# Cross-attention block on eight cores: one fp32 pass over the scores, by keys, with the maxima taken afterwards

## The chip, the cores and the metric

One Trainium2 chip, all eight cores, each with its own four of the 32 samples; no core talks to another. The metric is the device time of the slowest core in microseconds (us). Engines: TensorE (PE, and PEld for its weight loads), VectorE (DVE), ScalarE (ACT), GpSimd (POOL), and SyncE (SP), which issues the DMAs.

## The reference

Multi-head cross-attention with a residual and a layer norm, fp32: 32 samples of 56 queries (`x`), 1500 keys (`ctx_4096`), width 512, 32 heads of 16, a mask over the keys. A masked key's score is minus infinity.

```python
Q = (x @ Wq.T + bq);  K = (ctx @ Wk.T + bk);  V = (ctx @ Wv.T + bv)      # 32 heads of 16
scores = einsum('blhd,bvhd->bhlv', Q, K) / sqrt(16);  masked keys = -inf
attn = softmax(scores, axis=-1)
ctx = einsum('bhlv,bvhd->blhd', attn, V)
y = x + ctx @ Wo.T + bo;  out = layernorm(y) * ln_g + ln_b
```

## The kernel before

A core's work is cut into T = 16 turns, t = 4b + g: sample b of its four, and group g of eight heads (128 of the 512 columns of K). A group is four blocks j of 32 rows, each a pair of heads; a unit u = 4t + j is one pair. The 1500 keys are twelve chunks c of 125. PW = 112 is two heads by 56 queries.

In a turn, PE projects K for the turn (`project_k`, three parts of 500 keys) and a quarter of V (`project_v`, 24 steps of one chunk by 256 columns by a quarter of the contraction); each product of inputs split into high and low parts (fp32r) is three matmuls (hi.hi, hi.lo, lo.hi). `ps_k` and `ps_v`, one bank each, take the six parts of K and V in turn. ScalarE writes K's high part out of PSUM (`evict_k_hi`, L713), VectorE its low part (`evict_k_lo`, L922), and SP copies both into `kk` (L287 to L289), where one pair's 32 rows stand three times (96 rows), beside a row for the mask.

Every pair's scores are computed twice. `score_rows` (L424) has queries on the partitions and 1500 keys in three banks; VectorE takes each row's maximum (`row_max`, L930, L932, L934); `turn_max` (L430) turns the maximum into rows that become three more rows of the queries (`evict_max`, L737). `score_keys` (L446) then has keys on the partitions, 112 queries as columns, twelve matmuls for a pair, the mask and the maximum already inside the product. ScalarE takes the exponential from PSUM into `p_ring` (`exps`, L746, four chunks at once). `times_v` (L467, fp32) sums values times weights over the twelve chunks, four blocks of 32 output rows, 112 columns; VectorE sums each pair's exponentials over its chunks (`chunk_sum`, L942), and `denominators` (L475) sums those over the keys. `normalise` (L956 to L966) divides, picks each head's half and adds V's bias.

The order on each engine is written out by hand. PE's loop (L588 to L623) lays the four pairs of turn t-1 between the pieces of `project_k` and `project_v` of turn t, and runs `times_v` of turn t-2. The splits of the next sample's six pieces of 250 keys (`split_hi` on ScalarE, L705; `split_lo` on GpSimd, L1103) lie in the turns with g = 3 and the next one; `raw` holds three pieces, so pieces 3 to 5 are loaded once 0 to 2 are split. After the last turn come the output product (`out_product`), the residual and the layer norm.

## Time and profile before

| | |
|---|---|
| median of 3 runs (all of them) | 480.46 us (480.25, 480.46, 481.31) |
| the profiled execution's span, slowest core | 479.3 us; all cores 476.1 to 479.3 us |
| PE / PEld busy | 460.4 us (96%) / 418.1 us (87%) |
| DVE / ACT / POOL busy | 354.5 us (74%) / 210.5 us (44%) / 88.6 us (18%) |
| granted TensorE clock | 0.998 of 2.4 GHz over the span |
| DMA | 57.48 MB, of which 18.28 MB read from HBM |

The page gives busy time as a union of an engine's instructions; a matmul's record lasts longer than its place in the stream, so rates are read from the distance between starts. An fp32 matmul (neither operand fp32r) leaves two records and two weight loads, an fp32r one leaves one of each. Times of a timeline count from the span's start.

### The profile page before, as it was taken

To read this page: it belongs to the slowest core of one execution; us is meant where nothing else is said; L and a number is where in the kernel's file an instruction comes from. 1 tells how busy PE (TensorE), PEld (TensorE's weight loads), DVE (VectorE), ACT (ScalarE), POOL (GpSimd) and SP (SyncE) were. 2 spreads that over 40 slices of the span, in tenths; PEclk is the share of its full clock that TensorE was granted. 3 is DMA by queue.
4 is the path that set the end of the run, shared out by engine and by line. 5 is a ranking of instruction groups with operands and counts; after the bars stand their busy time and mean duration, and the time that the engine had idled before them with its cause. 6 is when DMAs were issued, how large, how long until landed. Compare 5 with 4: busy or idle time off the path is not lost. (4 is left out here: it accounts for less than half of the span.)

```text
span 479.3 us, 10927 instructions; the slowest of 8 cores (476.1 to 479.3 us)
## 1 busy us (share of the span) xinstructions
PE 460.4 (96%) x4613; PEld 418.1 (87%) x4613; DVE 354.5 (74%) x405; ACT 210.5 (44%) x404; POOL 88.6 (18%) x67
## 2 busy tenths in 40 slices
PE   1899999999999999999999999999999999999995
PEld 1697989989898998989899898989999798998983
DVE  2554797768777876787787678767867777786975
ACT  3544443465534334455534433355544334344543
POOL 5303000053200000033400000024500000000773
PEclk9999999999999999999999999999999999999999
DMA  7968443538264651558344561637525762442701
GB/s 189 294 176 232 99 98 81 114 97 202 55 131 93 184 114 25 122 120 209 71 101 99 163 129 34 145 75 203 123 61 119 189 147 49 98 98 57 159 3 40
DMA packets 20481, 57.48 MB, mean 120 GB/s; under 512 B 9352, under 2 KB 9480, under 8 KB 20176
## 3 DMA queue, kind: packets, MB, share of 16 engines
q1 hardware_dynamic: 20432, 56.78, 50.5%
q8 instruction: 37, 0.61, 0.5%
q14 instruction: 12, 0.10, 0.1%
HBM read 18.28 MB, written 0.46 MB: 39 GB/s over the span
## 5 line engine op out<-in xcount | busy, mean ns | idle before, releaser
L942 DVE TENSOR_REDUCE p_sum_sb<-p_ring_sb 125x112 f32<-125x1344 f32 x60 | 154.8, 2581 | 58.7 <-ACT p_ring_sb L746 57.4
L930 DVE TENSOR_REDUCE ps_rows<-ps_rows 112x1 f32<-112x1500 f32 x64 | 110.3, 1723 | 12.0 <-PE ps_rows L424 11.8
L746 ACT ACTIVATE p_ring_sb<-ps_keys 125x448 f32<-125x448 f32 x191 | 97.1, 543 | 37.3 <-PE ps_keys L446 35.8
L446 PEld LDWEIGHTS ps_keys<-qt_sb,kk_sb 99*125 99x125 f32 x764 | 97.6, 188 | 5.3 <-ACT p_ring_sb L746 0.4
L446 PE MATMUL ps_keys<-qt_sb,kk_sb 99*125 99x112 f32 x764 | 98.8, 265 | 0.3 <-ACT p_ring_sb L746 0.3
L404 PE MATMUL ps_v<-wv_hi_sb,c_hi_sb 128*125 128x256 f32 x248 | 70.7, 285 | 0.0
L406 PE MATMUL ps_v<-wv_hi_sb,c_lo_sb 128*125 128x256 f32 x248 | 69.8, 281 | 0.0
L405 PE MATMUL ps_v<-wv_lo_sb,c_hi_sb 128*125 128x256 f32 x248 | 69.6, 281 | 0.0
L1115 POOL TENSOR_TENSOR qt_sb<-q_sb,const_sb 96x448 fp32r<-96x448 f32 x16 | 14.9, 931 | 293.2 <-PE ps_keys L446 278.3
L424 PE MATMUL ps_rows<-kk_sb,qt_sb 97*112 97x500 f32 x192 | 56.9, 404 | 0.0
L1103 POOL TENSOR_TENSOR c_lo_sb<-raw_sb,c_hi_sb 128x1000 fp32r<-128x1000 f32 x19 | 40.9, 2154 | 60.6 <-ACT c_hi_sb L705 60.6
L380 PE MATMUL ps_k<-c_hi_sb,wk_hi_sb 128*128 128x500 f32 x120 | 48.6, 405 | 1.5 <-DVE k_lo_sb L922 1.5
L404 PEld LDWEIGHTS ps_v<-wv_hi_sb,c_hi_sb 128*125 128x125 f32 x248 | 46.1, 186 | 1.0
L405 PEld LDWEIGHTS ps_v<-wv_lo_sb,c_hi_sb 128*125 128x125 f32 x248 | 46.2, 186 | 0.7
L381 PE MATMUL ps_k<-c_lo_sb,wk_hi_sb 128*128 128x500 f32 x120 | 46.6, 388 | 0.0
L382 PE MATMUL ps_k<-c_hi_sb,wk_lo_sb 128*128 128x500 f32 x120 | 46.4, 386 | 0.0
L406 PEld LDWEIGHTS ps_v<-wv_hi_sb,c_lo_sb 128*125 128x125 f32 x248 | 46.0, 186 | 0.0
L731 ACT COPY v_sb_sb<-ps_v 125x512 f32<-125x512 f32 x31 | 18.2, 587 | 59.2 <-PE ps_v L406 59.2
L713 ACT ACTIVATE k_hi_sb<-ps_k,const_sb 128x500 fp32r<-128x500 f32 x31 | 21.0, 678 | 50.7 <-DMA kk_sb<-k_hi_sb 31.1
L737 ACT CAST qt_sb<-ps_rows 3x112 fp32r<-3x112 f32 x64 | 15.4, 241 | 61.7 <-PE ps_rows L430 61.0
L467 PEld LDWEIGHTS ps_o<-p_ring_sb,v_sb_sb 125*32 125x32 f32 x1536 | 36.4, 110 | 5.3 <-issue 4.8
L467 PE MATMUL ps_o<-p_ring_sb,v_sb_sb 125*32 125x112 f32 x1536 | 40.5, 260 | 0.0
(125 smaller groups left out, 672.3 us busy)
## 6 DMA issues: line engine op xcount, KB each, us to landing
kk_sb<-k_hi_sb SPq DMA_DIRECT2D x128, 187.5 KB, 3.3
kk_sb<-k_lo_sb SPq DMA_DIRECT2D x64, 187.5 KB, 3.1
raw_sb<-ctxT SPq DMA_DIRECT2D x21, 500.0 KB, 5.9
v_sb_sb<-ctxT SPq DMA_DIRECT2D x3, 500.0 KB, 11.7
p_ring_sb<-wvT SPq DMA_DIRECT2D x2, 512.0 KB, 12.8
p_ring_sb<-wqT SPq DMA_DIRECT2D x1, 1024.0 KB, 14.7
wo_out_sb<-woT SPq DMA_DIRECT2D x1, 1024.0 KB, 7.8
q_sb<-q_nat_sb SPq DMA_DIRECT2D x36, 28.0 KB, 1.9
```

The costliest lines, as they stand in the source:

```text
L380: nc.tensor.matmul(bank, wk_hi[:, g, k], c_hi[:, k, keys], start=(k == 0), stop=False)
L381: nc.tensor.matmul(bank, wk_hi[:, g, k], c_lo[:, k, keys], start=False, stop=False)
L382: mm = nc.tensor.matmul(bank, wk_lo[:, g, k], c_hi[:, k, keys], start=False, stop=(k == KT - 1))
L404: nc.tensor.matmul(bank, hi, wv_hi[:, h, k], start=(k == 0), stop=False)
L405: nc.tensor.matmul(bank, hi, wv_lo[:, h, k], start=False, stop=False)
L406: mm = nc.tensor.matmul(bank, lo, wv_hi[:, h, k], start=False, stop=(k == KT - 1))
L424: mm = nc.tensor.matmul(ps_rows[0:PW, c, 0:SQ], q, kk[0:KR + 1, j, c * SQ:(c + 1) * SQ], start=True, stop=True)
L446: mm = nc.tensor.matmul(key_bank(n)[0:SC, c * PW:(c + 1) * PW], kk[0:KR + 3, j, at:at + SC], q, start=True, stop=True)
L467: nc.tensor.matmul(ps_o[32 * j:32 * j + 32, 0:PW], v_sb[0:SC, c, at:at + 32], p_ring[0:SC, (t * NJ + j) % NPR, c], start=(c == 0), stop=(c ...
L746: nc.scalar.activation(p_ring[0:SC, u % NPR, i * SH:(i + 1) * SH], key_bank(n)[0:SC, 0:SH * PW].rearrange("p (c n) -> p c n", c=SH), ACT.E ...
L930: nc.vector.tensor_reduce(m, ps_rows[0:PW, :, 0:SQ], AX.XY, ALU.max).then_inc(raw_max_ready, 1)
L942: nc.vector.tensor_reduce(p_sum[0:SC, t % 2, j], p_ring[0:SC, u % NPR].rearrange("p c n -> p n c"), AX.X, ALU.add).then_inc(sum_ready, 1)
```

## The change

The three steps `score_rows`, `turn_max`, `score_keys` and all copies into `kk` go. K stays whole in fp32 (`k_sb`), written once by ScalarE. `score` multiplies, by keys, a pair's 32 rows of K (125 keys as the stationary operand) with 112 query columns, in fp32, block j at rows 32j into its own bank `ps_keys[j]`; ScalarE copies the raw scores into `p_ring` (now two turns deep). VectorE adds the mask and takes the running maximum over the twelve chunks (`chunk_top`), PE transposes the 125 by 112 maxima of each block (`turn_top`), VectorE reduces over the keys and spreads the result on a diagonal (`row_top`), a product with ones (`spread_top`) gives every key's partition the maxima, and VectorE adds the mask and subtracts them chunk by chunk (`shift`). ScalarE takes the exponential in place in SBUF. Each pair's values stand with 16 columns of ones between them (set once by GpSimd), so that `times_v`, now a head at a time with 56 columns, gives numerators and denominators at once; `chunk_sum` and `denominators` go, and `normalise` first gathers and swaps the denominators. `times_v` now trails by one turn.

```diff
+        p_ring = sb("p_ring", [P, 2, NJ, NCH, PW])
+        v_sb = sb("v_sb", [P, NCH, NPAIR, VW])
...
+        ps_keys = [psum(f"ps_keys{j}", [P, 512]) for j in range(NJ)]
+        ps_m = psum("ps_m", [P, 512])
-        m_raw = ps_rows[:, 0, 504:506]
...
-            def load_keys(t, j):
...
-                sp.dma_start(kk[0:32, j].bitcast(F32), k_hi[rows].bitcast(F32)).then_inc(kk_loaded[j], 16)
-                sp.dma_start(kk[32:64, j].bitcast(F32), k_lo[rows].bitcast(F32)).then_inc(kk_loaded[j], 16)
-                sp.dma_start(kk[64:96, j].bitcast(F32), k_hi[rows].bitcast(F32)).then_inc(kk_loaded[j], 16)
...
-            def score_rows(u):
...
-                for c in range(NQ):
-                    mm = nc.tensor.matmul(ps_rows[0:PW, c, 0:SQ], q, kk[0:KR + 1, j, c * SQ:(c + 1) * SQ],
-                                          start=True, stop=True)
-                mm.then_inc(rows_done, 1)
-            def turn_max(u):
-                pe.wait_ge(max_ready, u + 1)
-                nc.tensor.matmul(ps_rows[0:3, 0, 0:PW], m3[0:PW, u % 2], ident_r[0:PW],
-                                 start=True, stop=True).then_inc(max_turned, 1)
-            def score_keys(u, i):
...
-                    mm = nc.tensor.matmul(key_bank(n)[0:SC, c * PW:(c + 1) * PW], kk[0:KR + 3, j, at:at + SC], q,
-                                          start=True, stop=True)
...
+            def score(t, i):
+                b, g = divmod(t, NG)
+                pe.wait_ge(k_ready, t * NQ + i + 1)
+                if t == 0 and i == 0:
+                    pe.wait_ge(q_ready, 2 * NG)
+                if t or i:
+                    pe.wait_ge(scores_ready, NJ * (t * NQ + i))
                 for c in range(SH):
+                    key = i * SQ + c * SC
+                    for low, high in ((0, PC),):
+                        for j in range(NJ):
+                            rows = slice(32 * j, 32 * j + 32)
+                            mm = nc.tensor.matmul(
+                                ps_keys[j][low:high, c * PW:(c + 1) * PW], k_sb[rows, key + low:key + high],
+                                q_sb[rows, g, b].rearrange("p h l -> p (h l)"),
+                                start=True, stop=True, skip_group_check=True)
                 mm.then_inc(keys_done, 1)
...
+            def turn_top(t):
+                pe.wait_ge(top_ready, NCH * (t + 1))
+                if t:
+                    pe.wait_ge(shifted, NCH * t)
+                for j in range(NJ):
+                    mm = nc.tensor.transpose(ps_m[0:PW, j * SC:(j + 1) * SC], top[0:SC, j], ident[0:SC, 0:SC])
+                mm.then_inc(top_turned, 1)
+            def spread_top(t):
+                pe.wait_ge(diag_ready, t + 1)
+                nc.tensor.matmul(ps_m[0:SC, 0:NJ * PW], ones[0:PW, :],
+                                 diag[0:PW].rearrange("p j n -> p (j n)"),
+                                 start=True, stop=True).then_inc(spread_done, 1)
...
+                for c in chunks:
+                    if c % SH == 0:
+                        pe.wait_ge(exp_done, t * NQ + c // SH + 1)
+                    for h in range(2):
+                        for j in range(NJ):
+                            mm = nc.tensor.matmul(
+                                ps_o[32 * j:32 * j + 32, h * L:(h + 1) * L],
+                                v_sb[0:SC, c, g * NJ + j, HD * h:HD * h + 32],
+                                p_ring[0:SC, t % 2, j, c, h * L:(h + 1) * L],
+                                start=(c == 0 and h == 0), stop=(c == NCH - 1), skip_group_check=True)
...
+            for t in range(LAST):
+                score(t, 0)
+                project_k(t + 1, 0)
+                score(t, 1)
+                project_k(t + 1, 1)
+                if t:
+                    times_v(t - 1)
+                score(t, 2)
+                project_k(t + 1, 2)
+                project_v(t + 1, 0, 10)
+                turn_top(t)
+                project_v(t + 1, 10, 16)
+                spread_top(t)
+                project_v(t + 1, 16, 24)
...
+            def evict_scores(t, i):
+                act.wait_ge(keys_done, t * NQ + i + 1)
+                if t >= 2:
+                    act.wait_ge(pv_done, t - 1)
+                for j in range(NJ):
+                    nc.scalar.copy(p_ring[0:SC, t % 2, j, i * SH:(i + 1) * SH],
+                                   ps_keys[j][0:SC, 0:SH * PW].rearrange("p (c n) -> p c n", c=SH)).then_inc(
+                                       scores_ready, 1)
+            def exps(t, i):
+                act.wait_ge(shifted, t * NCH + (i + 1) * SH)
+                some = scores(t, slice(i * SH, (i + 1) * SH)).rearrange("p j c n -> p j (c n)")
+                nc.scalar.activation(some, some, ACT.Exp).then_inc(exp_done, 1)
...
+            for t in range(LAST):
+                b, g = divmod(t + 1, NG)
                 ahead = g == NG - 1 and b < B - 1
...
+                evict_scores(t, 0)
+                if t:
+                    exps(t - 1, 1)
+                evict_k(t + 1, 0)
+                if t:
+                    exps(t - 1, 2)
+                evict_scores(t, 1)
+                if g == 0 and b:
                     split_hi(b, 5)
...
                 if ahead:
                     split_hi(b + 1, 0)
...
+                evict_k(t + 1, 1)
                 if ahead:
                     split_hi(b + 1, 1)
...
+                evict_scores(t, 2)
                 if ahead:
                     split_hi(b + 1, 2)
...
+                evict_k(t + 1, 2)
+                if t == LAST - 1:
+                    split_wo_hi(0)
+                    split_att_hi(slice(0, NG), slice(0, TR), 2 * NG)
+                    split_wo_hi(1)
+                evict_v(t + 1, 0)
                 if ahead:
                     split_hi(b + 1, 3)
...
+                if t == LAST - 1:
+                    split_wo_hi(2)
+                    split_wo_hi(3)
+                evict_v(t + 1, 1)
                 if ahead:
                     split_hi(b + 1, 4)
...
+                exps(t, 0)
+                evict_v(t + 1, 2)
...
+            def chunk_top(t, c):
+                if c % SH == 0:
+                    dve.wait_ge(scores_ready, NJ * (t * NQ + c // SH + 1))
+                if t or c:
+                    dve.wait_ge(top_ready, t * NCH + c)
+                best = top[0:SC]
+                if c == 0:
+                    nc.vector.tensor_scalar(best, scores(t, c), mask_of(t, c), FLOOR, ALU.add, ALU.max).then_inc(
+                        top_ready, 1)
+                else:
+                    nc.vector.scalar_tensor_tensor(out=best, in0=scores(t, c), scalar=mask_of(t, c), in1=best,
+                                                   op0=ALU.add, op1=ALU.max).then_inc(top_ready, 1)
+            def row_top(t):
+                dve.wait_ge(top_turned, t + 1)
+                nc.vector.tensor_reduce(top_row[0:PW, :], ps_m[0:PW, 0:NJ * SC].rearrange("p (j n) -> p j n", j=NJ),
+                                        AX.X, ALU.max).then_inc(top_row_ready, 1)
+                dve.wait_ge(top_row_ready, t + 1)
+                nc.vector.tensor_tensor(diag[0:PW], ident[0:PW, 0:PW].unsqueeze(1).to_broadcast([PW, NJ, PW]),
+                                        top_row[0:PW, :].unsqueeze(2).to_broadcast([PW, NJ, PW]),
+                                        ALU.mult).then_inc(diag_ready, 1)
...
+            def shift(t, c):
+                if c == 0:
+                    dve.wait_ge(spread_done, t + 1)
                 nc.vector.scalar_tensor_tensor(
+                    out=scores(t, c), in0=scores(t, c), scalar=mask_of(t, c),
+                    in1=ps_m[0:SC, 0:NJ * PW].rearrange("p (j n) -> p j n", j=NJ),
+                    op0=ALU.add, op1=ALU.subtract).then_inc(shifted, 1)
...
-            def row_max(u):
...
-                nc.vector.tensor_reduce(m, ps_rows[0:PW, :, 0:SQ], AX.XY, ALU.max).then_inc(raw_max_ready, 1)
...
-            def chunk_sum(u):
...
-                nc.vector.tensor_reduce(p_sum[0:SC, t % 2, j], p_ring[0:SC, u % NPR].rearrange("p c n -> p n c"),
-                                        AX.X, ALU.add).then_inc(sum_ready, 1)
...
-                nc.vector.reciprocal(o_rec[:, :], ps_o[:, PW:PW + L]).then_inc(rec_ready, 1)
+                nc.vector.tensor_scalar(o_swap[:, 0], ps_o[:, 0:L], odd_mask, None, ALU.mult).then_inc(
+                    den_odd_ready, 1)
+                dve.wait_ge(den_odd_ready, t + 1)
+                nc.vector.scalar_tensor_tensor(
+                    out=o_swap[:, 1], in0=ps_o[:, L:PW], scalar=even_mask, in1=o_swap[:, 0],
+                    op0=ALU.mult, op1=ALU.add).then_inc(den_ready, 1)
+                dve.wait_ge(den_ready, t + 1)
+                nc.vector.stream_shuffle(o_swap[:, 2], o_swap[:, 1], SWAP).then_inc(den_swapped, 1)
+                dve.wait_ge(den_swapped, t + 1)
+                nc.vector.reciprocal(o_rec[:, :], o_swap[:, 2]).then_inc(rec_ready, 1)
...
+            for t in range(T):
+                for c in range(2 * SH):
+                    chunk_top(t, c)
+                if t:
+                    normalise(t - 1)
+                for c in range(2 * SH, NCH):
+                    chunk_top(t, c)
+                row_top(t)
+                for c in range(NCH):
+                    shift(t, c)
...
```

## Rows read from the trace of the kernel before

**Rows 1.** The page: busy time of each engine, and the granted clock by slices
```profile
PE 460.4 (96%) x4613; PEld 418.1 (87%) x4613; DVE 354.5 (74%) x405; ACT 210.5 (44%) x404; POOL 88.6 (18%) x67
PEclk9999999999999999999999999999999999999999
```

**Rows 2.** Timeline of PE, one turn (start us, length us, engine, line, operation, count)
```profile
202.09 0.55 PE L446 MATMUL ps_keys<-qt_sb,kk_sb 99*125 99x112 f32 x4
...
202.53 0.45 PE L380 MATMUL ps_k<-c_hi_sb,wk_hi_sb 128*128 128x500 f32 x1
...
203.95 0.98 PE L446 MATMUL ps_keys<-qt_sb,kk_sb 99*125 99x112 f32 x8
...
205.49 0.39 PE L380 MATMUL ps_k<-c_hi_sb,wk_hi_sb 128*128 128x500 f32 x1
...
209.57 0.54 PE L446 MATMUL ps_keys<-qt_sb,kk_sb 99*125 99x112 f32 x4
...
214.39 2.51 PE L467 MATMUL ps_o<-p_ring_sb,v_sb_sb 125*32 125x112 f32 x96
216.72 0.42 PE L475 MATMUL ps_o<-p_sum_sb,ones_sb 125*32 125x56 f32 x16
217.06 0.64 PE L446 MATMUL ps_keys<-qt_sb,kk_sb 99*125 99x112 f32 x4
...
219.92 0.28 PE L404 MATMUL ps_v<-wv_hi_sb,c_hi_sb 128*125 128x256 f32 x1
...
223.47 0.54 PE L446 MATMUL ps_keys<-qt_sb,kk_sb 99*125 99x112 f32 x4
...
230.20 0.45 PE L380 MATMUL ps_k<-c_hi_sb,wk_hi_sb 128*128 128x500 f32 x1
```

**Rows 3.** Timeline of PE at the end of the first turn; chain of work near the end
```profile
36.83 0.39 PE L380 MATMUL ps_k<-c_hi_sb,wk_hi_sb 128*128 128x500 f32 x1
...
474.00 0.71 DVE stats_sb L1055
```

**Rows 4.** Timelines of PE and PEld elsewhere: an fp32 product, and loads of 125 columns
```profile
27.93 4.70 PE L362 MATMUL ps_rows<-p_ring_sb 128*128 128x224 f32 x24
...
440.74 0.96 PEld L446 LDWEIGHTS ps_keys<-qt_sb,kk_sb 99*125 99x125 f32 x8
```

**Rows 5.** Groups by line: line, engine, operation, tiles, shapes, count | busy us, mean ns | idle
```profile
L930 DVE TENSOR_REDUCE ps_rows<-ps_rows 112x1 f32<-112x1500 f32 x64 | 110.3, 1723 | 12.0 <-PE ps_rows L424 11.8
L705 ACT CAST c_hi_sb<-raw_sb 128x1000 fp32r<-128x1000 f32 x21 | 21.5, 1025 | 3.6 <-DMA raw_sb<-ctxT 3.6
L922 DVE SCALAR_TENSOR_TENSOR k_lo_sb<-ps_k,const_sb,k_hi_sb 128x500 fp32r<-128x500 f32 x31 | 22.6, 730 | 2.4 <-ACT k_hi_sb L713 2.3
L754 ACT CAST wk_hi_sb<-wo_out_sb 128x512 fp32r<-128x512 f32 x4 | 2.4, 627 | 0.0
L915 DVE TENSOR_TENSOR c_lo_sb<-raw_sb,c_hi_sb 128x1000 fp32r<-128x1000 f32 x2 | 2.4, 1201 | 1.4 <-ACT c_hi_sb L705 1.4
L1004 DVE TENSOR_TENSOR q_nat_sb<-att_sb,q_nat_sb 128x224 fp32r<-128x224 f32 x4 | 1.3, 384 | 0.0
```

**Rows 6.** Timeline of DVE and ACT, a normalise and two exponentials
```profile
439.71 0.51 DVE L956 RECIPROCAL o_rec_sb<-ps_o 128x56 f32<-128x56 f32 x1 [0.65 <-PE ps_o L475]
...
440.25 0.28 DVE L958 SCALAR_TENSOR_TENSOR o_odd_sb<-ps_o,const_sb,o_rec_sb 128x56 f32<-128x56 f32 x1
...
440.44 0.28 DVE L961 SCALAR_TENSOR_TENSOR ps_o<-ps_o,const_sb,o_rec_sb 128x56 f32<-128x56 f32 x1
...
440.82 0.28 DVE L966 SCALAR_TENSOR_TENSOR att_sb<-ps_o,const_sb,o_odd_sb 128x56 f32<-128x56 f32 x1
...
441.50 0.98 ACT L746 ACTIVATE p_ring_sb<-ps_keys 125x448 f32<-125x448 f32 x2 [0.40 <-PE ps_keys L446]
```

**Rows 7.** Timeline of POOL and DVE where both split pieces of the context
```profile
20.74 2.15 POOL L1103 TENSOR_TENSOR c_lo_sb<-v_sb_sb,c_hi_sb 128x1000 fp32r<-128x1000 f32 x1 [5.05 <-ACT c_hi_sb L705]
...
22.19 1.77 DVE L915 TENSOR_TENSOR c_lo_sb<-v_sb_sb,c_hi_sb 128x1000 fp32r<-128x1000 f32 x1 [0.17 <-ACT c_hi_sb L705]
```

More of the change, by code:

```diff
@@ L31 @@
 PW = 2 * L
-HW = NJ * PW
 NX = B * L
@@ L458, in times_v @@
+            def times_v(t, chunks=range(NCH)):
+                g = t % NG
+                if chunks[0] == 0:
                     if t:
@@ L473, in add_sums @@
-            def add_sums(j, sums, first=True, last=True):
-                for h in range(2):
-                    mm = nc.tensor.matmul(
-                        ps_o[32 * j:32 * j + 32, PW:PW + L], ones[0:SC, h], sums[:, h * L:(h + 1) * L],
-                        start=(first and h == 0), stop=(last and h == 1), skip_group_check=True)
-                return mm
-            def denominators(t):
-                pe.wait_ge(sum_ready, (t + 1) * NJ)
-                for j in range(NJ):
-                    mm = add_sums(j, p_sum[0:SC, t % 2, j])
-                mm.then_inc(pv_done, 1)
@@ L551, in _ @@
             pe.wait_ge(consts_set, 1)
-            pe.wait_ge(ident_ready, 1)
-            project_k(1, 0)
-            score_rows(0)
-            project_k(1, 1)
-            turn_max(0)
-            project_k(1, 2, range(0, 2))
-            score_keys(0, 0)
-            score_keys(0, 1)
-            score_rows(1)
-            project_k(1, 2, range(2, 4))
-            project_v(1, 0, 3)
-            score_keys(0, 2)
-            turn_max(1)
-            project_v(1, 3, 5)
-            score_keys(1, 0)
@@ L668, in _ @@
+            score(LAST, 0)
             out_product(0, 0)
-            score_keys(u + 1, 0)
-            score_keys(u + 1, 1)
-            score_rows(u + 2)
+            out_product(0, 1)
+            score(LAST, 1)
             times_v(LAST - 1)
-            denominators(LAST - 1)
-            score_keys(u + 1, 2)
-            turn_max(u + 2)
-            out_product(0, 1)
-            score_keys(u + 2, 0)
-            score_keys(u + 2, 1)
-            score_rows(u + 3)
+            score(LAST, 2)
@@ L682, in _ @@
             out_product(1, 0)
-            score_keys(u + 2, 2)
-            turn_max(u + 3)
             out_product(1, 1)
-            for i in range(NSH):
-                score_keys(u + 3, i)
-            times_v(LAST, 0)
-            times_v(LAST, 1)
-            last_denominators_first()
-            times_v(LAST, 2)
-            last_denominators_rest()
+            turn_top(LAST)
+            spread_top(LAST)
             add_residual()
             out_product(1, 2)
+            times_v(LAST)
             out_product(1, 3)
@@ L889, in _ @@
             split_att_hi(2, slice(TR, NX), T - 1)
-            evict_max(u + 3)
-            exps(u + 2, C)
-            exps(u + 3, AB)
-            exps(u + 3, C)
+            for i in range(NQ):
+                exps(LAST, i)
             act.wait_ge(consts_set, 1)
```

621 lines of the change are left out of this document (101 added, 520 removed).

## The prediction

> **What bounds the kernel now.** The page comes first: PE is busy 96% of the span and its clock stays at full speed in all forty slices, while VectorE has a quarter and ScalarE more than half of the span free [rows 1]. Busy time alone could hide waiting, so the second view is PE's timeline over one turn. From one `project_k` to the same place a turn later it is 202.53 to 230.20, 27.67 us, and the stages stand back to back [rows 2]. Worked out by distances between starts: a pair's four plus eight `score_keys`, its `turn_max` and its `score_rows` take 0.44 and 1.54 us, so the four pairs 7.9; 18 matmuls of `project_k` take 4.08, 0.227 each, so 36 of them 8.2; 30 of `project_v` take 3.55, 0.118 each, so 72 of them 8.5; `times_v` takes 2.33 and the denominators 0.34. That is 27.3, and 0.4 goes at the seams. So each turn costs what PE issues, and sixteen turns are 443 of 479 us. The rest is 36.8 us until the first turn's values are through, and the last 5.3 us from the layer norm's statistics to the end [rows 3].
>
> **What goes, and what stays on PE.** `score_rows`, `turn_max`, `score_keys` and the denominators go: 8.2 us a turn. `project_k` and `project_v` stay, 16.7 us. With `load_keys` 192 copies between SBUF regions leave SP's queue, and the loads of the context pass nothing any more; no PE wait in the steady turns was theirs, so this is costed at nothing. VectorE loses `chunk_sum`, `row_max` and `evict_k_lo`.
>
> **What comes on PE.** Four terms a turn.
>
> (1) `score`: 48 fp32 matmuls of 32 rows, 125 stationary columns, 112 moving ones. An fp32 matmul leaves two records, and each streams its columns twice: 24 records of 224 columns in 4.70 us is about 0.19 each, against 448 columns at 2.4 GHz, 0.187 [rows 4]. So one of the 96 records streams for 0.093 us and needs a load of 125 columns; eight such loads come about 0.11 us apart [rows 4]. No row shows four blocks of 32 rows at once. The nearest are the four blocks of 32 output columns in `times_v`: 96 records of 112 columns in 2.33 us, 0.024 each, a quarter of the 0.093 that one streams [rows 2]; they run four abreast. Ends: four abreast, 24 rounds of 0.11, 2.6 us; one after the other, 96 loads of 0.11, 10.6 us. I take 2.6, as the column blocks are the same use of the array turned round, plus 0.3 for entering and leaving each of the three stretches (an estimate from the 0.4 at today's seams): 3.5 us, 1.2 a stretch.
>
> (2) `times_v`: 192 records of 56 columns. The denominators have this very shape, and their 16 take at most 0.34 us, 0.021 each, seam included; streamed four abreast they would need 0.012 [rows 2]. Ends: 2.2 us, and 4.7 at the 0.024 of today's records. I take 0.014, near the stream, since a seam is paid once: 2.7 us.
>
> (3) `turn_top`: four transposes of 125 columns. By an fp32 product's rows 4 x 2 x 0.19 x 125/224 is 0.85; if one pass does, a quarter of it. I take 0.6. (4) `spread_top`: two records of 448 columns, 2 x 0.19 x 2 = 0.8 us [rows 4].
>
> PE's sum is 16.7 + 3.5 + 2.7 + 0.6 + 0.8 = 24.3 us a turn, against 27.3.
>
> **What hides behind it.** ScalarE: an `evict_scores` is four copies of 448 columns, and two such operations take 0.98 us now, so 1.9 [rows 6]; an `exps` of 1792 columns from SBUF, with 627 ns at 512 and 1025 at 1000 columns, is 1.7 [rows 5]; an `evict_k` and an `evict_v` 0.7 each. Three of each a turn and 1.5 splits of 1.03 make 16.6 us. VectorE: a `chunk_top` reads two SBUF tensors of 448 columns; 384 ns at 224 and 1201 at 1000 give 0.62, and 0.04 from one to the next that waits for it, 0.66 [rows 5, 6]. A `shift` reads PSUM: 730 ns at 500 columns and 280 at 56 give 0.68, and neighbours that don't wait start 0.09 sooner than that (0.19 instead of 0.28), 0.60 [rows 5, 6]. `row_top` is a reduction of 500 columns (1723 ns at 1500, so 0.68) and a product of 448, 1.4 in all. `normalise` takes 1.4 now, and three more operations of 0.28 make it 2.3 [rows 6]. Sum: 7.8 + 7.2 + 1.4 + 2.3 = 18.7 us. Both engines have room; what counts is the order.
>
> **The chain through a turn**, from the end of `spread_top` at 0. VectorE has four `shift`s done at 2.5, ScalarE then does `exps(t,0)` to 4.2, `evict_v` to 4.9, `evict_scores(t+1,0)` to 6.8. PE has by then done the last eight steps of V, `score(t+1,0)` and a part of K: 2.85 + 1.2 + 2.7 = 6.75. Its wait for the evicted banks in `score(t+1,1)` costs next to nothing, but there is nothing to spare. Behind it, queued on PE: score 1.2, K 2.7, `times_v` 2.7 (its last `exps` is through at 10.9, PE comes at 10.8), score 1.2, K 2.7, ten steps of V 3.55: `turn_top` at 20.95. For it, VectorE must be through: the second `evict_scores` ends at 12.8 (behind two `exps` and an `evict_k`), four `chunk_top`s to 15.4, `normalise` to 17.7, the last four to 20.4. Slack half a microsecond. Then 0.6, six steps of V 2.1 (over `row_top`), 0.8 and some 0.2 until the result is readable: 24.65. With today's unlisted 0.4, 25.05 us a turn.
>
> **At a change of sample** two things add. K's last part needs piece 5 split: ScalarE comes to it at 12.8, GpSimd's half ends at 16.0, and PE would have started at 14.7, so 1.5. And VectorE's operations on two SBUF tensors slow down beside GpSimd's splits: one that should take 1.20 took 1.77 next to a split that covered 0.7 us of it [rows 7]; three or four of five splits fall on `chunk_top`s, 2.1. Together 3.6, three times: 11.
>
> **The sum.** 36.8 to the first `score`; first turn (no `times_v`, VectorE's chain last) 20; fifteen turns at 25.05, 375.8, less 1.4 as the last has no projections; 11; from the last `spread_top` twelve `shift`s 7.3, `exps` 1.7, a third of `times_v` 1.1, `normalise` 2.3 and an fp32 product 1.0, 13.4; the end 5.3. That is 460.9 as a span, and the median stands 1.1 above the span now: **462 us**. It breaks even where a turn costs 26.3, only 1.2 more.
>
> **Rivals.** *A: the row blocks do not run abreast.* Then `score` is 10.6 + 0.9, a turn some 7.5 longer, 565 us; slower. It decides from a `score` of 4.7 us a turn on. For it: no row shows such blocks. Against it: the column blocks do, in the same fp32.
>
> *B: a block's load does not hide behind its own stream.* Rounds of 0.11 + 0.093 instead of 0.11: 4.9 instead of 2.6, a turn 1.9 longer, less at the changes of sample, 483 us. Against it: in `project_v` a load of 125 columns (0.11) and 256 streamed (0.107) come every 0.118 [rows 2, 4]. The Trainium skill, "TensorE: Matmul & The Clock Gate", Part 3 (The mechanism), says that a load overlaps running matmuls only where the row group differs, which is this rival; by that rule the score would be 4.9, and `project_v`'s spacing here does not agree with it.
>
> *C: narrow records don't come faster than today's 0.024.* Then `times_v` is 4.7, 2.0 more a turn, 485 us. Against it: sixteen of the shape within 0.34. The same page of the Trainium skill, Part 1 ("Wait — 56ns, not 53.3ns?"), puts a floor of about 25 ns between starts however narrow the matmul; by it `times_v` would be 192 x 0.025, 4.8. The denominators, at 0.021 or less, are below that floor.
>
> *D: VectorE decides.* If its new operations take 15% more than scaled, the half microsecond is gone: eight `chunk_top`s 0.7 and `normalise` 0.3 more, four `shift`s 0.4 at the head, less 0.5, so 0.9 a turn, 478 us.
>
> **How the numbers follow.** Forecast 0.52, own range 447 to 474; A 0.15; B 0.10; C 0.09; D 0.14. The forecast and most of D (0.09) are faster, B and C mostly slower but with 0.04 faster between them, A slower: faster 0.65, within 0.2% (about what a measurement can tell from no change) 0.03, slower 0.32. The range reaches over D, B and C and leaves out A and a little at each end: 445 to 500.
>
> **What would show it.** Records of `score` in clusters of four with a round of about 0.11 us, a stretch of 1.2 us; `times_v` 2.7 us a turn; turns of about 25 us and 28 at a change of sample; PE's waits small, and put down to ScalarE's evictions before the second `score`. Records of `score` 0.1 us apart one by one would be A, rounds of 0.2 B, `times_v` near 4.7 C, and long PE waits for VectorE ahead of `turn_top` D. Beyond these, a lower granted clock would break the sum, since every rate above stands at full clock.

## The result and the profile after

The changed kernel took 472.4 us (median of three runs, 470.8 to 474.8), beside 480.9 us for the kernel before on the same chip: a ratio of 0.984, 95% interval 0.980 to 0.987. So it is faster, by 8.5 us where 18.5 were forecast (480.5 to 462). In some runs, one of this kernel among them, cores of one die were granted a lower clock than the others and the time was some per cent longer; such runs are left out, which leaves `spread` two runs and `shift128` and `nopool` one each.

The profiled execution took 474.8 us with a span of 473.0 on the slowest core, core 4; the eight cores lie between 464.4 and 473.0. The page of the kernel after, its busy times, the granted clock in 40 slices, the queue that carries instructions, and four groups (line, engine, operation, tiles, count | busy us, mean ns | idle before, and what ended it):

```profile
PE 419.6 (89%) x6489; PEld 362.7 (77%) x6489; DVE 336.1 (71%) x573; ACT 256.3 (54%) x426; POOL 65.1 (14%) x38
...
PEclk9999999998999998989999999999999999999856
...
q8 instruction: 51, 0.84, 0.7%
...
L644 DVE SCALAR_TENSOR_TENSOR top_sb<-p_ring_sb,mask_bias_sb,top_sb 125x448 f32<-125x448 f32 x176 | 141.5, 804 | 45.0 <-ACT p_ring_sb L508 39.9
L659 DVE SCALAR_TENSOR_TENSOR p_ring_sb<-p_ring_sb,mask_bias_sb,ps_m 125x448 f32<-125x448 f32 x192 | 115.0, 675 | 25.4 <-PE ps_m L364 25.4
L515 ACT ACTIVATE p_ring_sb<-p_ring_sb 125x1792 f32<-125x1792 f32 x48 | 82.9, 1730 | 50.1 <-DVE p_ring_sb L659 50.1
L508 ACT COPY p_ring_sb<-ps_keys 125x448 f32<-125x448 f32 x192 | 89.1, 569 | 38.2 <-PE ps_keys L348 38.1
```

PE fell from the 96% of [rows 1] to 89% of the span, and the clock row has dips, which that of before has not. PE's records rose from 4613 to 6489. L644 is `chunk_top`, L659 `shift`, L515 `exps`, L508 `evict_scores`.

PE's timeline of a turn in which nothing waits, the answer to [rows 2] (start us, length us, engine, line, operation, count; L364 `spread_top`, L348 `score`, L306 `project_k`, L382 `times_v`, L359 `turn_top`):

```profile
245.35 0.92 PE L364 MATMUL ps_m<-diag_sb,ones_sb 112*125 112x448 f32 x2
...
249.06 1.14 PE L348 MATMUL ps_keys<-q_sb_sb,k_sb_sb 32*125 32x112 f32 x32
250.13 0.50 PE L306 MATMUL ps_k<-c_hi_sb,wk_hi_sb 128*128 128x500 f32 x1
...
257.02 2.57 PE L382 MATMUL ps_o<-p_ring_sb,v_sb_sb 125*32 125x56 f32 x192
259.52 1.14 PE L348 MATMUL ps_keys<-q_sb_sb,k_sb_sb 32*125 32x112 f32 x32
...
267.00 0.59 PE L359 MATMUL ps_m<-const_sb,top_sb 125*112 125x125 f32 x4
...
269.56 0.92 PE L364 MATMUL ps_m<-diag_sb,ones_sb 112*125 112x448 f32 x2
```

A stretch of score takes 1.07 us (249.06 to 250.13), `times_v` 2.50, the turn 24.21. That is shorter than the 25.05 forecast: no wait of PE lies in such a turn, and PE's own sum of 24.3, less 0.5 that `score` and `times_v` took less, plus the 0.4 of the seams, is the same 24.2. But only four of fifteen turns are within 0.25 us of that; the others take 25.4 to 30.2. Three views say why. First PE's waits over the span (line, what ended them: us in total, times, longest):

```profile
PE ps_m L359 <- DVE top_sb L644: 9.4, 3, 4.4
PE ps_o L382 <- issue: 8.8, 6, 1.8
PE ps_keys L348 <- issue: 6.1, 4, 2.4
...
PE ps_m L364 <- DVE diag_sb L652: 2.5, 2, 1.4
PE ps_k L306 <- POOL c_lo_sb L772: 1.3, 1, 1.3
```

"issue" is time in which PE waited for nothing that the profile shows. Before had not one such wait over 0.12 us. Ten are here, all in `times_v` or a `score`, nine of them between the first `spread_top` and the last turn, of 0.80 to 2.35 us: 14.25 us together. These are called stalls from here on. One of them in the timeline of PE and PEld, in the middle of a `times_v`, and under it the DMA traffic of the 6 us from 230 in 40 slices:

```profile
230.87 2.02 PEld L382 LDWEIGHTS ps_o<-p_ring_sb,v_sb_sb 125*32 125x32 f32 x158 [0.35 <-issue]
230.87 2.17 PE L382 MATMUL ps_o<-p_ring_sb,v_sb_sb 125*32 125x56 f32 x158
...
234.71 0.68 PE L382 MATMUL ps_o<-p_ring_sb,v_sb_sb 125*32 125x56 f32 x34 [1.68 <-issue]
```

```profile
GB/s 0 0 0 0 0 0 0 0 0 0 0 0 0 0 0 0 109 0 0 0 0 0 0 0 0 0 0 0 0 0 0 0 0 0 0 0 0 0 0 109
DMA packets 2, 0.03 MB, mean 5 GB/s; under 512 B 0, under 2 KB 0, under 8 KB 0
...
q8 instruction: 2, 0.03, 2.2%
```

The first 158 records run at full pace, 0.014 us each, then PE stands for 1.68 us, until 234.71. The only traffic up to then is a packet of 16 KB on the instruction queue, begun at 232.4; the second packet in view begins at 235.9. The page has 51 such packets for 12,978 records of PE and PEld, some 254 a packet, and the page of before had 37 for 9,226. From the packets' times in the trace, for all nine stalls:

| packet landed at (us) | 69.68 | 152.11 | 177.73 | 204.63 | 233.42 | 309.20 | 336.57 | 362.42 | 389.75 |
|---|---|---|---|---|---|---|---|---|---|
| PE goes on | 71.10 | 153.59 | 179.07 | 206.00 | 234.71 | 310.45 | 338.13 | 363.87 | 391.22 |
| later by | 1.42 | 1.48 | 1.34 | 1.37 | 1.29 | 1.25 | 1.55 | 1.45 | 1.47 |

Second, the granted clock, by stretches (stretch: its length, busy us of PE, PEld, DVE, ACT and POOL with counts, then the granted clock, DMA share and GB/s):

```profile
108.80:112.10 3.30, 3.30 (x17) 3.30 (x16) 1.05 (x2) 0.00 (x1) 0.00 (x0) 0.50 0.30 120
177.00:180.40 3.40, 1.89 (x46) 1.58 (x35) 3.18 (x10) 0.35 (x1) 0.00 (x0) 1.00 0.02 5
180.50:183.80 3.30, 3.30 (x9) 2.66 (x8) 2.08 (x4) 1.39 (x4) 0.00 (x0) 0.50 0.00 0
446.70:460.20 13.50, 8.90 (x131) 5.51 (x135) 10.27 (x18) 4.03 (x3) 0.00 (x0) 0.50 0.00 1
```

The clock is at 1.0 while PE stalls (177.56 to 179.07), and behind that at 0.50, the lower of its two levels, though PE is then busy. There are four such stretches in the turns of this core, each behind a stall or a wait. A turn with one, 27.51 us, with its stall of 1.51, is 1.8 longer than 24.2 and the stall make. The fourth row lies in the tail, the stretch from the last turn to the end.

Third, the first change of sample (timeline of POOL's splits, VectorE's `chunk_top`s and PE's `turn_top`):

```profile
97.99 5.05 POOL L772 TENSOR_TENSOR c_lo_sb<-raw_sb,c_hi_sb 128x1000 fp32r<-128x1000 f32 x2
98.55 2.48 DVE L644 SCALAR_TENSOR_TENSOR top_sb<-p_ring_sb,mask_bias_sb,top_sb 125x448 f32<-125x448 f32 x1
...
103.13 4.68 DVE L644 SCALAR_TENSOR_TENSOR top_sb<-p_ring_sb,mask_bias_sb,top_sb 125x448 f32<-125x448 f32 x4
...
107.87 0.64 PE L359 MATMUL ps_m<-const_sb,top_sb 125*112 125x125 f32 x4 [4.36 <-DVE top_sb L644]
```

One `chunk_top` takes 2.48 us there instead of 0.68. Of 176, the 24 that overlap a split of GpSimd take 1.56 us on the mean, the rest 0.68. `shift` takes 0.675 us in both cases.

### The profile page after: what moved, and what is told of

Its sections match the earlier page's. It is cut to its first block, busy times and chain, and to the rows that moved or that the text cites. A ratio compares the mean times of both kernels' runs of the same rounds, so it can differ in the third digit from the quotient of the medians.

```text
span 473.0 us, 14399 instructions; the slowest of 8 cores (464.4 to 473.0 us)
## 1 busy us (share of the span) xinstructions
PE 419.6 (89%) x6489; PEld 362.7 (77%) x6489; DVE 336.1 (71%) x573; ACT 256.3 (54%) x426; POOL 65.1 (14%) x38
## 4 chain that ended last, share of the span: by engine, by line
PE 70%; DVE 12%; ACT 7%; issue 6%; DMA 3%; POOL 1%; SPq 0%; DVEq 0%; ACTq 0%
PE ps_keys L348 8%; PE ps_k L306 6%; PE ps_o L382 6%; DVE top_sb L644 6%; PE ps_k L308 5%; PE ps_k L307 5%; PE ps_v L331 5%; PE ps_v L330 5%; PE ps_v L329 5%; PE ps_k L329 3%; PE ps_k L331 3%; PE ps_k L330 3%; DVE p_ring_sb L659 3%; PE ps_m L364 3%; ACT p_ring_sb L515 3%
## 5 line engine op out<-in xcount | busy, mean ns | idle before, releaser
L644 DVE SCALAR_TENSOR_TENSOR top_sb<-p_ring_sb,mask_bias_sb,top_sb 125x448 f32<-125x448 f32 x176 | 141.5, 804 | 45.0 <-ACT p_ring_sb L508 39.9
L659 DVE SCALAR_TENSOR_TENSOR p_ring_sb<-p_ring_sb,mask_bias_sb,ps_m 125x448 f32<-125x448 f32 x192 | 115.0, 675 | 25.4 <-PE ps_m L364 25.4
L515 ACT ACTIVATE p_ring_sb<-p_ring_sb 125x1792 f32<-125x1792 f32 x48 | 82.9, 1730 | 50.1 <-DVE p_ring_sb L659 50.1
L508 ACT COPY p_ring_sb<-ps_keys 125x448 f32<-125x448 f32 x192 | 89.1, 569 | 38.2 <-PE ps_keys L348 38.1
L348 PE MATMUL ps_keys<-q_sb_sb,k_sb_sb 32*125 32x112 f32 x1536 | 56.5, 281 | 6.3 <-issue 6.1
L348 PEld LDWEIGHTS ps_keys<-q_sb_sb,k_sb_sb 32*125 32x125 f32 x1536 | 47.4, 184 | 16.3 <-issue 12.9
L382 PEld LDWEIGHTS ps_o<-p_ring_sb,v_sb_sb 125*32 125x32 f32 x3072 | 40.8, 112 | 18.9 <-issue 16.8
L382 PE MATMUL ps_o<-p_ring_sb,v_sb_sb 125*32 125x56 f32 x3072 | 44.6, 217 | 11.7 <-issue 8.8
L306 PE MATMUL ps_k<-c_hi_sb,wk_hi_sb 128*128 128x500 f32 x120 | 51.5, 429 | 1.3 <-POOL c_lo_sb L772 1.3
L329 PE MATMUL ps_k<-wv_hi_sb,c_hi_sb 128*125 128x256 f32 x136 | 40.1, 295 | 1.2 <-DVE wv_lo_sb L705 1.2
L331 PE MATMUL ps_k<-wv_hi_sb,c_lo_sb 128*125 128x256 f32 x136 | 38.8, 285 | 0.0
L330 PE MATMUL ps_k<-wv_lo_sb,c_hi_sb 128*125 128x256 f32 x136 | 38.8, 285 | 0.0
```

The lines of the kernel that those rows point to most:

```text
L306: nc.tensor.matmul(bank, wk_hi[:, g, k], c_hi[:, k, keys], start=(k == 0), stop=False)
L329: nc.tensor.matmul(bank, hi, wv_hi[:, h, k], start=(k == 0), stop=False)
L330: nc.tensor.matmul(bank, hi, wv_lo[:, h, k], start=False, stop=False)
L331: mm = nc.tensor.matmul(bank, lo, wv_hi[:, h, k], start=False, stop=(k == KT - 1))
L348: mm = nc.tensor.matmul(ps_keys[j][low:high, c * PW:(c + 1) * PW], k_sb[rows, key + low:key + high], q_sb[rows, g, b].rearrange("p h l -> ...
L382: mm = nc.tensor.matmul(ps_o[32 * j:32 * j + 32, h * L:(h + 1) * L], v_sb[0:SC, c, g * NJ + j, HD * h:HD * h + 32], p_ring[0:SC, t % 2, j, ...
```

## The experiments

Lengths of the turns on core 0 (us from one `spread_top` to the next; in brackets PE's stalls put down to issue), for the kernel after and six of the runs below:

| turn | after | shift128 | spread | nopool | ptop | ptop_spread | ptop_two |
|---|---|---|---|---|---|---|---|
| 1 | 26.0 (1.59) | 25.8 (1.13) | 24.9 | 26.3 (1.94) | 25.9 (1.46) | 24.8 | 24.3 |
| 2 | 30.3 | 28.8 (1.48) | 30.8 | 24.2 | 25.5 | 26.1 | 25.6 |
| 3 | 25.5 | 26.0 (1.42) | 25.9 | 24.2 | 25.3 | 25.3 | 25.3 |
| 4 | 25.6 (0.93) | 25.8 (1.31) | 24.8 | 25.2 (0.53) | 25.3 (0.65) | 24.8 | 25.6 (0.79) |
| 5 | 25.4 (0.97) | 24.2 | 24.8 | 25.7 (1.24) | 26.0 (1.53) | 24.8 | 24.3 |
| 6 | 27.7 (1.72) | 30.9 | 28.7 | 25.9 (1.44) | 27.2 (1.45) | 26.1 | 25.6 |
| 7 | 25.9 (1.45) | 26.0 (0.86) | 25.5 | 27.7 (1.72) | 25.9 (1.38) | 25.3 | 25.3 |
| 8 | 24.2 | 25.7 (1.30) | 24.9 | 24.2 | 24.2 | 24.8 | 24.4 |
| 9 | 24.2 | 27.6 (1.55) | 24.8 | 24.2 | 24.2 | 24.8 | 24.3 |
| 10 | 26.9 (0.82) | 28.8 (1.62) | 30.2 | 26.3 (1.72) | 26.9 (1.13) | 26.1 | 26.9 (0.92) |
| 11 | 25.9 (1.49) | 25.6 | 25.5 | 29.7 (2.29) | 25.8 (1.24) | 25.3 | 25.3 |
| 12 | 26.0 (1.58) | 24.2 | 24.9 | 25.8 (1.36) | 26.1 (1.60) | 24.8 | 24.4 |
| 13 | 25.8 (1.39) | 25.2 (0.63) | 24.8 | 25.8 (1.38) | 25.8 (1.37) | 24.8 | 24.3 |
| 14 | 24.4 | 25.4 (0.75) | 24.8 | 24.4 | 24.2 | 24.9 | 24.4 |

The splits for the next sample fall in turns 2, 6 and 10, and their last in 3, 7 and 11.

**Only the place of a packet's edge (`shift128`).** 32 small matmuls more stand ahead of PE's first work.

```diff
+            pe.wait_ge(consts_set, 1)
+            for _ in range(32):
+                nc.tensor.matmul(ps_m[0:32, 0:8], ones[0:32, 0:32], ones[0:32, 0:8], start=True, stop=True)
             project_first_k(0)
```

> The changed kernel with 32 tiny fp32 matmuls (some 128 instructions) more at TensorE's very start, before the first projection, while it waits for the first loads. Nothing in the turns is changed; only the place of a packet's edge in the stream of instructions moves by 128 of 256. In the changed kernel the turns without a stall in times_v or the score are t = 2, 8, 9 and 14, one to two in six, as about 812 instructions a turn leave 40 to 45 over three packets of 256. Theory S: the pattern comes three turns earlier: no stall at t = 5, 6, 11 and perhaps 12, and stalls at t = 8 and 9, which had none; the time stays within 4 us of 473. Rival W: the stalls stay in the same turns, 1, 4 to 7 and 10 to 13.

It took 471.7 us. The turns without a stall became 5, 6, 11 and 12, and 8 and 9 got one; no semaphore, tile or order inside a turn had changed. That is what theory S (PE stands for want of instructions) has, and it refutes rival W (a wait that the profile does not name). The same run shows something else: turn 2 now has a stall and only 1.1 us of wait for VectorE, turn 6 has no stall and waits 4.36 us ahead of `turn_top`. In the kernel after it is the other way round. So a stall covers a part of VectorE's lateness, and the two don't add up.

**The same instructions, spread out (`spread`).** `times_v` is cut into thirds, laid between wide matmuls.

```diff
                 score(t, 0)
-                project_k(t + 1, 0)
+                project_k(t + 1, 0, range(2))
+                if t:
+                    times_v(t - 1, range(SH))
+                project_k(t + 1, 0, range(2, KT))
                 score(t, 1)
-                project_k(t + 1, 1)
+                project_k(t + 1, 1, range(2))
                 if t:
-                    times_v(t - 1)
+                    times_v(t - 1, range(SH, 2 * SH))
+                project_k(t + 1, 1, range(2, KT))
+                if t:
+                    times_v(t - 1, range(2 * SH, NCH))
                 score(t, 2)
```

> The changed kernel with the same instructions on TensorE, in another order: times_v of a turn is cut into its three thirds, one inside project_k's first part, one inside its second, one behind it, instead of all 192 records at once behind the second part. Theory S, the supply of instructions: TensorE's own instructions arrive in packets of 16 KB on an instruction queue of the DMAs, and in nine turns of the changed kernel TensorE stands still for 0.6 to 2.4 us in the middle of times_v or of the score behind it and goes on 1.3 to 1.5 us after such a packet has landed (14.6 us of stalls in all); four stretches of 3.4 us at half clock follow such stalls or a wait. With wide matmuls between the thirds the stalls go, and the half-clock stretches with them: undisturbed turns stay at 24.2 us, the slowest core's span falls from 473 to about 455, the time to 456. Rival W, a wait that the profile does not name: the stalls stay where times_v or the score stand, and the time stays within 3 us of 473. Rival N, fetching simply costs so much per packet: the stalls move to other places with the same sum, 14 us, and the time stays.

It took 470.8 and 472.6 us (before: 479.4), no gain on the kernel after, and the median span of the eight cores is 466.3 and 468.2 in its two runs, against 466.2 to 466.8 in the three of the kernel after. Yet the stalls are gone, and every turn away from the changes of sample takes 24.8 to 24.9. Waits of PE on core 0:

```profile
PE ps_m L359 <- DVE top_sb L650: 14.7, 4, 3.8
...
PE ps_k L306 <- POOL c_lo_sb L778: 1.9, 3, 0.6
...
PE ps_o L382 <- issue: 0.8, 1, 0.8
```

One issue wait is left, 0.8 us in the last turn. In its place `turn_top` waits 3.64 us in each of turns 2, 6 and 10, where the kernel after on the same core waited 4.36, 1.26 and 1.34; in turns 2 and 10 the clock falls to half during or right behind this wait. Rival N (each packet costs its time wherever it falls) is out, as the sum of the stalls went; the expectation's time failed. The further cuts cost 0.6 us a turn, and what the stalls had covered at the changes of sample came out.

**What the changes of sample cost (`nopool`).** GpSimd's subtraction is left out behind the first sample (8 columns of one quarter are written, so the later samples' low parts are stale).

```diff
-                nc.gpsimd.tensor_tensor(c_lo[:, :, keys], piece(b, i), c_hi[:, :, keys].bitcast(F32),
+                some = slice(0, KT) if b == 0 else slice(0, 1)
+                some_keys = keys if b == 0 else slice(i * SP_, i * SP_ + 8)
+                nc.gpsimd.tensor_tensor(c_lo[:, some, some_keys], piece(b, i)[:, some, 0:some_keys.stop - some_keys.start],
+                                        c_hi[:, some, some_keys].bitcast(F32),
```

> The changed kernel without GpSimd's subtraction for the samples behind the first: each of those eighteen operations writes 8 columns of one quarter only, so the low part of the context is that of the first sample, and the time is that of a kernel that leaves this work out. It prices the change of sample. In the changed kernel chunk_top takes 0.68 us, but 1.56 (up to 2.53) where GpSimd is at work, 24 of 176 of them. Theory: chunk_top falls to 0.68 everywhere, the waits of 4.4 us (turn_top of t = 2), 1.3 (project_k of t = 3), 1.1 and 1.3 us go, the stalls for instructions stay: the span falls by 7 to 9 us, to about 465. Rival: the slow chunk_tops lie in VectorE's slack except the first, and the time falls by less than 4 us.

It took 463.5 us, in its one run; the median span fell from 466.6 to 456.7, by 9.9. PE's waits at the changes of sample, 8.2 us in the kernel after on the mean of its cores, are gone. Turn 2 became 24.2, and the stalls stayed, with two stretches at half clock (turns 7 and 11).

**The same without leaving anything out (`ptop`).** The running maximum goes into a PSUM bank that is free at that time.

```diff
-                best = top[0:SC]
+                best = ps_m[0:SC, 0:NJ * PW].rearrange("p (j n) -> p j n", j=NJ)
...
-                    nc.vector.scalar_tensor_tensor(out=best, in0=scores(t, c), scalar=mask_of(t, c), in1=best,
+                    nc.vector.scalar_tensor_tensor(out=best if c < NCH - 1 else top[0:SC], in0=scores(t, c),
+                                                   scalar=mask_of(t, c), in1=best,
```

> The changed kernel with the running maximum of chunk_top in the PSUM bank ps_m, which is free at that time, instead of SBUF; only the last of the twelve writes SBUF, for turn_top. Each of the other eleven then has one operand in SBUF instead of two. Theory P, VectorE's operation with two SBUF operands is what GpSimd's splits slow down: shift, with one operand in SBUF and one in PSUM, takes 0.675 us beside GpSimd as without; so chunk_top stays near 0.68 us beside the splits, PE's waits of 4.4, 1.1 and 1.3 us for chunk_top go as they did without GpSimd's work, and the cores' median span falls from 466.6 to about 457 (456.2 without GpSimd's work), the time from 472 to about 463. Stalls for instructions stay. Rival: GpSimd holds VectorE up whatever the operands, and the time stays within 2 us.

It took 464.8 us, 0.969 of before (0.964 to 0.973), with a median span of 458.8. `chunk_top` by line, in `nopool` and in `ptop`:

```profile
L644 DVE SCALAR_TENSOR_TENSOR top_sb<-p_ring_sb,mask_bias_sb,top_sb 125x448 f32<-125x448 f32 x176 | 122.8, 698 | 49.7 <-ACT p_ring_sb L508 44.6
```

```profile
L646 DVE SCALAR_TENSOR_TENSOR ps_m<-p_ring_sb,mask_bias_sb,ps_m 125x448 f32<-125x448 f32 x160 | 110.3, 689 | 40.0 <-ACT p_ring_sb L508 35.5
```

With all of GpSimd's work back, 689 ns instead of 804: what was slow is VectorE's operation with two operands in SBUF. The result went to PSUM as well, but that is not the cause: the last of the twelve and `shift`, which read one operand from PSUM and write SBUF, take 0.68 us beside GpSimd too. The Trainium skill, "SBUF — State Buffer", Who interferes with whom, says that a VectorE instruction with two SBUF inputs contends with a GpSimd one that reads SBUF, and one with at most one such input doesn't; the runs agree (1.56 us against 0.68, and 0.69 with one).

**Both edits (`ptop_spread`), and a cut with one seam less (`ptop_two`).**

```diff
                 project_k(t + 1, 0)
+                if t:
+                    times_v(t - 1, range(SH))
                 score(t, 1)
                 project_k(t + 1, 1)
                 if t:
-                    times_v(t - 1)
+                    times_v(t - 1, range(SH, NCH))
                 score(t, 2)
```

> Both edits at once: the running maximum in PSUM, and times_v in thirds between the parts of project_k. Theory: in the run with the thirds alone the stalls for instructions were gone, undisturbed turns took 24.83 instead of 24.2 us as each further third costs a seam, and the gain was lost because at each change of sample turn_top then waited 3.6 us for chunk_top, which the stalls ahead of it had covered before. With that wait gone all turns take 24.8 to 25: from a span of 464.8 us on an undisturbed core less 17.6 us, what its six turns at the changes took above 24.84, some 447, the slowest core 450, the time about 451. Rival, that stalls and sample changes cost nothing once both are gone because VectorE decides: above 460.

> The running maximum in PSUM, and times_v cut in two: its first third between project_k's first part and the second score, the other two thirds where all of it stood. No part of project_k is cut, so there is one seam less than with three thirds. By the theory of the instruction supply 448 narrow instructions in a row become 320, or 0.85 us more time for a packet, so stalls of 1.3 to 1.7 us fall to 0.4 to 0.9 in the same share of turns, and the half-clock stretches become rare: turns of 24.4 without a stall and 25 with one, the slowest core 450, the time 449 to 454.

The thirds took 455.1 us, 0.950 of before (0.946 to 0.953); the cut in two (the diff above) 453.1, 0.945 (0.942 to 0.948). Median spans of the eight cores, for the two edits apart and together:

| | maximum in SBUF | in PSUM |
|---|---|---|
| `times_v` whole | 466.6 | 458.8 |
| in thirds | 466.3 | 451.4 |

The cut is worth 0.3 us alone (nothing by the second run of `spread`, at 468.2) and 7.4 with the other edit. In these four traces PE's waits at the changes of sample are, on the mean of the eight cores, 8.2 us in the kernel after, 12.8 with the thirds alone, and 4.3 with the maximum in PSUM, whether `times_v` is cut or not; stretches at half clock in the turns number 1.9, 2.5, 0.9 (PSUM alone) and none (both) a core. So alone the cut uncovered 4.6 us of waits and brought no less time at half clock; with its own 0.6 a turn that is about what it saved in stalls. The expected 451 was 4 us too low: the changes of sample still take 1.3 and 0.5 us more than a quiet turn. With the cut in two the quiet turns are 24.3 to 24.4, and in the fourteen turns of the table two stalls of 0.8 and 0.9 us are left; none of these turns is at half clock.

**The tail (`two_again`, `two_warm`, `two_tail`, `two_tail_warm`).** The next four ran on one chip, the first as the measure of the others.

> The kernel with the running maximum in PSUM and times_v cut in two once more, as the measure for the other three of this call on the same chip: 453 us, within 1.5.

> The same with 43 matmuls of 500 columns into a score bank that nobody reads any more, put on TensorE in the waits of the last turn and the tail (8 ahead of turn_top, 5 ahead of spread_top, 11, 5 and 5 ahead of the thirds of the last times_v, 9 ahead of the last out_product). It asks what the tail's half clock costs: in all runs so far the granted clock falls to 0.5 some 3 us after TensorE's long waits ahead of the last turn_top and spread_top begin, and stays there for most of the last 22 us; spread_top then takes 1.86 us instead of 0.92, a third of times_v 1.5 to 1.7 instead of 0.85, the last product 2.05 instead of 1.0. Theory: the clock falls because TensorE waits; with the matmuls it stays at 1.0, and the 0.9, 0.8 and 1.0 us of these three, which nothing hides, come back: 2 to 3 us less, 450.5. Rival: the clock falls whatever TensorE does in that stretch, the matmuls run at half clock too, take twice their time and make the end later by up to 5 us.

> The kernel with the running maximum in PSUM and times_v in two, with the last turn in another order: ScalarE evicts the second part of the last scores ahead of the exponentials of the turn before, TensorE computes the third part ahead of the last third of that turn's times_v, and VectorE normalises that turn behind row_top instead of ahead of the last four chunk_tops. By the trace these four wait for an eviction 1.6 us later than they need to, and for a normalise of 2.2 us of which 1.1 then lies beside spread_top: the first shift of the last turn comes 2 us earlier, the time about 451. Rival: VectorE's two later steps only change places, within 0.5 us.

> Both edits of the tail. If the clock theory and the order theory both hold and lie one after the other, 2 us and 2.5 us add up: about 448.5 us. If they overlap, as the shorter waits of the new order leave the extra matmuls no room, they delay the chain and it is slower than either alone, 450 to 453.

```diff
+            keep_busy(8)
             turn_top(LAST)
+            keep_busy(5)
             spread_top(LAST)
```

```diff
             exps(LAST - 1, 1)
+            evict_scores(LAST, 1)
             exps(LAST - 1, 2)
-            evict_scores(LAST, 1)
             evict_scores(LAST, 2)
```

The measure took 453.0 us. With the added matmuls (the first diff, in part) 450.6; with the new order (the second, in part) 450.0; with both 449.5. By ratio to before: 0.945 (0.942 to 0.948), 0.938 (0.935 to 0.942), 0.940 (0.936 to 0.944) and 0.938 (0.935 to 0.941). Windows of core 0 from the last turn on, first of `two_again`, then of `two_warm`:

```profile
426.00:450.00 24.00, 10.08 (x201) 5.61 (x199) 13.36 (x30) 7.87 (x8) 2.52 (x2) 0.58 0.07 20
```

```profile
426.00:448.00 22.00, 14.40 (x233) 9.50 (x231) 13.90 (x31) 7.89 (x8) 2.53 (x2) 0.93 0.07 22
```

The clock stays up where PE is kept at work, so the lower level follows PE's waiting and not this stretch; the last product takes 1.11 us instead of 2.05. On core 0 the time from the last `spread_top` to the end fell from 22.0 to 20.8 us, less than the 2 to 3 expected: the last product gave 0.9 and `spread_top` 0.3. The last third of `times_v` took 0.99 us instead of 1.72 and gave nothing, as `normalise` stands behind VectorE's reciprocal, which waits for ScalarE's root in both. The order's effect, VectorE's first `shift` of the last turn, is there: 424.20 in `two_tail`, 426.70 in `two_again`, on core 0; counted from the `spread_top` before, 2.0 us of these 2.5. The two gains overlap: 0.5 us of the second is left, which the intervals don't tell from none.

**The same cause at a second place (`two_tail_diag`, `two_tail_warm_diag`).** `row_top`'s maxima go to PSUM as well.

```diff
-        top_row = sb("top_row", [P, NJ])
+        top_row = ps_o[:, 500:500 + NJ]
```

> The kernel with the running maximum in PSUM, times_v in two and the new order of the last turn, with row_top's four maxima a row in four free columns of the PSUM bank ps_o instead of SBUF, so that the product behind them has one operand in SBUF instead of two. It tests the same cause at a second place, and the last wait of TensorE that is left at the changes of sample: there the product takes 2.42 us beside a split of GpSimd instead of 0.62 to 0.66, and spread_top waits 1.1 us for it, at t = 2, 6 and 10. Theory: the product stays below 0.75 us, the three waits go, 3 x 1.1 us: 450.0 becomes about 447. Rival: the wait of 0.8 us that project_k has for GpSimd's last split one turn later grows by what is saved, and the time stays within 0.7 us.

> The same with the 43 further matmuls in the waits of the last turn and the tail. They gained 0.5 us on top of the new order, within what two runs differ by; by that, 446 to 447 us.

The product behind `row_top` (L658), in `two_tail` and here:

```profile
L658 DVE TENSOR_TENSOR diag_sb<-const_sb,top_row_sb 112x448 f32<-112x448 f32 x16 | 15.4, 964 | 0.6
```

```profile
L658 DVE TENSOR_TENSOR diag_sb<-const_sb,ps_o 112x448 f32<-112x448 f32 x16 | 9.9, 621 | 0.6
```

964 ns became 621, and PE's waits for it went from 4.8 us in four to 1.4 in one, that of the last turn. The chip's own runs of before were slower (482.1 us), so ratios count: 0.929 (0.926 to 0.931) without the added matmuls, 0.929 (0.926 to 0.931) with them; 448.4 and 447.8 us. The median span of `two_tail_diag` is 443.6, against 445.8 in `two_tail` on another chip: 2.2 of the 3.3 us expected. But it reached its first `spread_top` later, at 56.2 instead of 54.4 us; the fourteen turns from there, which the edit bears on, fell from 349.8 to 345.4 us (medians of the eight cores). These are the fastest versions; by the ratios (0.929 over 0.984) they are some 5.6% under the kernel after.

## Why the prediction was right or wrong

Side and range held; the gain was forecast more than twice too large. That the time lies inside the range is in part luck, as an error of 12.8 us in the quiet turns, to the good, met one of 21 us to the bad. By the prediction's own terms, on core 4 of the profiled execution:

| term | forecast (us) | after (us) |
|---|---|---|
| a stretch of `score` | 1.2 | 1.07 |
| `times_v` | 2.7 | 2.50 |
| `chunk_top`, without and beside GpSimd | 0.66, some 1.2 | 0.68, 1.56 |
| `shift`, pace | 0.60 | 0.60 |
| `exps`, `evict_scores` | 1.7, 1.9 | 1.73, 1.86 |
| `normalise`, `row_top` | 2.3, 1.4 | 2.26, 1.34 |
| a quiet turn | 25.05 | 24.2 |
| to the first `spread_top` | 56.8 | 55.7 |
| fifteen turns with the changes of sample | 385.4 | 394.8 |
| last `spread_top` to the end | 18.7 | 22.6 |
| span | 460.9 | 473.0 |

**What failed is the step from a turn to fifteen**, the terms 375.8, less 1.4, and 11: 385.4 became 394.8 us. It took the pace of one stretch of narrow records for the pace of all, as if TensorE's instructions were always at hand. A turn has some 800 of them, three packets instead of two. Where a packet's edge falls into the 448 instructions of `times_v` and the score behind it, PE stands 0.8 to 2.4 us: 14.25 us in nine turns. The four stretches at half clock cost 1.6 to 1.9 each, 7.1 in all: what their turns, 30.16, 27.51, 28.68 and 27.80 us, have over 24.2 and their waits and stalls. The prediction had named a lower clock as what would break the sum, and gave it no price. Together that is 21 us, of which the shorter quiet turn (0.85 us, fifteen times, 12.8) gave back more than half.

**The change of sample** was sized well as a whole: 11 us forecast, 9.9 measured by `nopool`. Its inside was not. `project_k`'s wait for the last split was 1.3 us, near the 1.5, in the one change where no stall came ahead of it, and none in the other two; VectorE's part, 2.1 a change, showed as a wait of 4.36 where no stall came ahead of it and of 1.1 to 1.3 where one did. The forecast let it add to the turns; it partly hid in stalls that the forecast didn't have.

**The tail** is 3.9 us over. `spread_top` to the first `shift`, 1.9 us, had been left out of the sum of 13.4; the last product took 2.05 instead of 1.0, at half clock; and `normalise` began some 1.0 us after the last third of `times_v`, behind VectorE's statistics of the first rows, whose reciprocal waited for ScalarE's root. The 5.3 behind it held.

**The rivals.** A is out: 96 records one after the other would be 10.6 us a turn, and three stretches take 3.2. B would have made a stretch at least 8 rounds of 0.2, 1.6 us; it is 1.07, 0.13 a round with entering and leaving. The Trainium skill, "TensorE: Matmul & The Clock Gate", Part 3 (The mechanism), has loads overlap running matmuls only where the row group differs. A round's four blocks do differ in it, but a block's next load and its own stream do not; with the 0.11 and 0.093 of the prediction they would make 0.20 a round one after the other, and the 0.13 does not agree with that. C is out: 192 records in 2.50 us are 13 ns each, the 0.014 of the sum. The Trainium skill, on the same page, Part 1 ("Wait — 56ns, not 53.3ns?"), puts a floor of some 25 ns between starts; the 13 ns are below it, and the measurement decides. D happened in three turns of fifteen, by GpSimd and not by operations that scale worse. The prices of A and D do not follow from their terms: 7.5 and 0.9 us more in each of fifteen turns would be 574.5 and 475.5 us, not 565 and 478; neither would have changed a side.

## What to carry to other kernels

Count the instructions of a stretch beside their time: where many narrow ones follow each other, their supply can be what comes last, and it shows as "issue" in the middle of a group, with a packet on the instruction queue just ahead of the end. Put wide work between them, at a seam that is there anyway. And before a stall is removed, look for what it covers: here the cut of `times_v` brought nothing until VectorE's chain was freed from GpSimd, by giving each of its operations one operand in PSUM.

## What was not expected of the hardware

TensorE's instructions come in packets of 16,384 bytes on a DMA queue, and after each of the nine stalls PE goes on 1.25 to 1.55 us behind the landing of one. The Trainium skill, "Runtime: NRT & Kernel Launch", Instruction fetch mechanics, tells of refills in 16 KiB blocks and calls the cost at an edge mostly hidden; the size agrees with the trace, and the cost is hidden in the wide stretches, where none of the ten issue waits lies, and not always in the narrow ones: up to 2.35 us. That a stall of 1.5 us is followed by a stretch at half clock in some turns and not in others (27.8 and 26.0 us for turn 12 on cores 4 and 0, with stalls of 1.8 and 1.6) stays open.
